# Adjacency in four row tiles behind X of graph 0, identity added in place, row statistics of six graphs one by one

### Which function is being tuned?

```python
h = jnp.maximum(_layernorm(x, axis=-1), 0.0)
x = x + _L0_gnn_ref(h, adj, ...)

def _L0_gnn_ref(features, A, W1, b1, g1, be1, W2, b2, g2, be2):
    A_norm = A + jnp.eye(n, dtype=A.dtype)
    deg = jnp.sum(A_norm, axis=0) + jnp.sum(A_norm, axis=1) - jnp.diagonal(A_norm)
    dinv = jax.lax.rsqrt(deg)
    A_hat = A_norm * dinv[:, None] * dinv[None, :]
    agg = jnp.einsum('nm,bmd->bnd', A_hat, features)
    x = agg.reshape(-1, d)
    h = jax.nn.relu(_batchnorm(x @ W1.T + b1, g1, be1))
    out = h @ W2.T + b2
    out = _batchnorm(out, g2, be2)
    return out.reshape(b, n, -1)
```

### What does the change do?

X of graph 0 and the identity are loaded first, then the transposed adjacency in four row tiles with a semaphore each. VectorE adds the identity into the diagonal block of each tile in place and sums the tile's rows; ScalarE, TensorE and GpSimd work tile by tile on A + I, so the separate diagonal buffer Dg and its two passes over matH and matL go. Since later stages need the raw adjacency, SyncE reloads the four diagonal blocks once the head no longer reads adjT. Row statistics (and loads of the first two graphs) are made for one graph at a time up to graph 5, in pairs from there; VectorE makes the low parts of matL 2 and 3 and of graphs 0 and 1, GpSimd those of matL 0 and 1; ScalarE copies dinvB. TensorE runs 12 products ahead of the sums and 6 behind them whose results nobody reads. In the eigenvalue start several semaphores become one counter (not shown).

```diff
...
-PAIRS = GRAPHS // 2
-
-LN_TILES = [2 * NT] * PAIRS + [NT] * (4 * OWN) + [1] * (NT * OWN) + [NT] * OWN
+SINGLES = 6
+X_GROUPS = [(b,) for b in range(SINGLES)] + [(b, b + 1) for b in range(SINGLES, GRAPHS, 2)]
+
+X_LOADS = [(b,) for b in range(OWN)] + [(b, b + 1) for b in range(OWN, GRAPHS, 2)]
+
+LN_TILES = [len(graphs) * NT for graphs in X_GROUPS] + [NT] * (4 * OWN) + [1] * (NT * OWN) + [NT] * OWN
...
-            if j < PAIRS:
-                both = ln_of(RSTD, j).rearrange("p (b t) -> p b t", b=2)
-                g.tensor_tensor(both, both, dinv.unsqueeze(1).to_broadcast([P, 2, NT]), ALU.mult).then_inc(ln_scale, 1)
+            if j < LN_L1:
+                graphs = len(X_GROUPS[j])
+                scale = ln_of(RSTD, j).rearrange("p (b t) -> p b t", b=graphs)
+                g.tensor_tensor(scale, scale, dinv.unsqueeze(1).to_broadcast([P, graphs, NT]), ALU.mult).then_inc(ln_scale, 1)
                 pool.wait_ge(ln_scale, j + 1)
...
-                    sp.dma_start(X[:] if j == 0 else XR[:, 2 * j - OWN:2 * j - OWN + 2], d["x"][:, 2 * j:2 * j + 2]).then_inc(x_in[j], 16)
-
-                sp.dma_start(adjT[:], d["adjT"]).then_inc(adjT_in, 16)
+                    first, last = X_LOADS[j][0], X_LOADS[j][-1] + 1
+                    sp.dma_start(X[:, first:last] if last <= OWN else XR[:, first - OWN:last - OWN], d["x"][:, first:last]).then_inc(x_in[j], 16)
+
+                x_load(0)
+                sp.dma_start(W[:, 0:1, :], d["blocks"][:, 0:1, :]).then_inc(w_ident, 16)
+                for m in range(NT):
+                    sp.dma_start(adjT[:, m, :], d["adjT"][:, m, :]).then_inc(adjT_in[m], 16)
                 sp.dma_start(COL[:], d["columns"]).then_inc(vec_in, 16)
-                sp.dma_start(W[:, 0:1, :], d["blocks"][:, 0:1, :]).then_inc(w_ident, 16)
-                x_load(0)
                 x_load(1)
+                x_load(2)
                 sp.dma_start(W[:, 1:EARLY_BLOCKS, :], d["blocks"][:, 1:EARLY_BLOCKS, :]).then_inc(w_early, 16)
-                x_load(2)
+                x_load(3)
+                x_load(4)
+
+                sp.wait_ge(mat_hi, NT)
+                sp.wait_ge(mat_lo_pool, 2)
+                sp.wait_ge(mat_lo_dve, 2)
+                sp.wait_ge(setup_sums, 1)
+                for m in range(NT):
+                    blk = slice(m * P, (m + 1) * P)
+                    sp.dma_start(adjT[:, m, blk], d["adjT"][:, m, blk]).then_inc(adj_in, 16)
                 sp.dma_start(adjN[:], d["adjN"]).then_inc(adj_in, 16)
-                for j in range(3, PAIRS):
+                for j in range(5, len(X_LOADS)):
...
-                    act.wait_ge(adjT_in, 16)
                     for m in range(NT):
+                        act.wait_ge(diag_ok, m + 1)
                         a.activation(matH[:, m, :], adjT[:, m, :], ACT.Copy).then_inc(mat_hi, 1)
 
                 def normalize(b):
 
                     if b >= 2:
                         act.wait_ge(lo_ok, b - 1)
-                    act.wait_ge(x_in[b // 2], 16)
-                    act_norm_relu(act, b // 2, NT * (b % 2), b, hn[:, b % 2]).then_inc(norm_ok, 1)
+                    act.wait_ge(x_in[load_of(b)], 16)
+                    j = group_of(b)
+                    act_norm_relu(act, j, NT * X_GROUPS[j].index(b), b, hn[:, b % 2]).then_inc(norm_ok, 1)
...
+                            act.wait_ge(setup_sums, 2)
+                            a.activation(dinvB[:], bank(7), ACT.Copy).then_inc(dinvB_ok, 1)
...
-                for m in range(2, NT):
+                pool_power(pool, 0)
+                for m in range(2):
                     pool.wait_ge(mat_hi, m + 1)
                     g.tensor_tensor(matL[:, m, :], adjT[:, m, :], matH[:, m, :].bitcast(F32), ALU.subtract).then_inc(mat_lo_pool, 1)
-                pool_power(pool, 0)
                 pool.wait_ge(deg_ok, 1)
                 g.tensor_tensor(dinv, deg, MHALF[:, 0:NT], ALU.pow).then_inc(dinv_ok, 1)
                 pool.wait_ge(dinv_ok, 1)
                 pool_scales(pool, 0)
-                low_part(0)
                 pool_rstd(pool, 1)
-                low_part(1)
+                pool_rstd(pool, 2)
+                pool_rstd(pool, 3)
                 low_part(2)
-                pool_rstd(pool, 2)
+                pool_rstd(pool, 4)
+                low_part(3)
+                pool_rstd(pool, 5)
                 for b in range(GRAPHS):
-                    if b + 3 < GRAPHS:
+                    if b and b + 3 < GRAPHS:
                         low_part(b + 3)
-                    if b % 2 == 1 and b // 2 + 3 < PAIRS:
-                        pool_rstd(pool, b // 2 + 3)
+                    if b % 2 == 1 and b // 2 + SINGLES < LN_L1:
+                        pool_rstd(pool, b // 2 + SINGLES)
                     m = b - S_SLOT
                     if 0 <= m < NT:
 
-                        pool.wait_ge(adj_in, 16)
+                        pool.wait_ge(adj_in, 16 * (NT + 1))
                         g.tensor_tensor(PB[:, m, :], adjN[:, m, :], adjT[:, m, :], ALU.add).then_inc(s_ok, 1)
...
-                    dve.wait_ge(x_in[j], 16)
-                    dve_moments(dve, j, lambda i: x_rows(2 * j + i // NT)[:, i % NT, :])
+                    dve.wait_ge(x_in[load_of(X_GROUPS[j][0])], 16)
+                    dve_moments(dve, j, lambda i: x_rows(X_GROUPS[j][i // NT])[:, i % NT, :])
...
+                def low_part(b):
+
+                    dve.wait_ge(hi_ok, b + 1)
+                    v.tensor_tensor(hnL[:, b % 2], hn[:, b % 2], hnH[:, b % 2].bitcast(F32), ALU.subtract).then_inc(lo_ok, 1)
+
                 def setup():
 
-                    dve.wait_ge(adjT_in, 16)
-                    step(v.reduce_sum(colsum, adjT[:], X_AXIS))
-                    dve.wait_ge(vec_in, 16)
-                    step(v.scalar_tensor_tensor(deg, colsum, 1.0, cols("adj_diag"), ALU.add, ALU.subtract))
                     x_moments(0)
                     dve.wait_ge(w_ident, 16)
                     for m in range(NT):
-                        last = v.tensor_tensor(Dg[:, m, :], adjT[:, m, m * P:(m + 1) * P], ident, ALU.add)
-                    last.then_inc(dg_ok, 1)
-                    for m in range(2):
-                        dve.wait_ge(mat_hi, m + 1)
-                        last = v.tensor_tensor(matL[:, m, :], adjT[:, m, :], matH[:, m, :].bitcast(F32), ALU.subtract)
-                    last.then_inc(mat_lo_dve, 1)
+                        blk = slice(m * P, (m + 1) * P)
+                        dve.wait_ge(adjT_in[m], 16)
+                        v.tensor_tensor(adjT[:, m, blk], adjT[:, m, blk], ident, ALU.add).then_inc(diag_ok, 1)
+                        dve.wait_ge(diag_ok, m + 1)
+                        last = v.reduce_sum(colsum[:, m:m + 1], adjT[:, m, :], X_AXIS)
+                    step(last)
+
+                    dve.wait_ge(vec_in, 16)
+                    step(v.scalar_tensor_tensor(deg, colsum, -1.0, cols("adj_diag"), ALU.add, ALU.subtract))
                     dve.wait_ge(setup_sums, 1)
                     v.tensor_tensor(deg, deg, bank(6)[:, 0:NT], ALU.add).then_inc(deg_ok, 1)
-                    v.tensor_copy(rowsum, bank(6)[:, 0:NT]).then_inc(rowsum_ok, 1)
-                    dve.wait_ge(mat_lo_dve, 1)
-                    dve.wait_ge(dg_ok, 1)
-                    dve.wait_ge(mat_lo_pool, NT - 2)
-                    diagonal(lambda m: Dg[:, m, :], mat_lo)
+                    v.tensor_scalar(rowsum, bank(6)[:, 0:NT], -1.0, None, ALU.add).then_inc(rowsum_ok, 1)
+                    for m in range(2, NT):
+                        dve.wait_ge(mat_hi, m + 1)
+                        v.tensor_tensor(matL[:, m, :], adjT[:, m, :], matH[:, m, :].bitcast(F32), ALU.subtract).then_inc(mat_lo_dve, 1)
+                    x_moments(1)
                     high_part(0)
-                    x_moments(1)
+                    low_part(0)
+                    x_moments(2)
                     high_part(1)
-
-                    dve.wait_ge(setup_sums, 2)
-                    v.tensor_copy(dinvB[:], bank(7)).then_inc(dinvB_ok, 1)
-                    x_moments(2)
+                    low_part(1)
+                    x_moments(3)
...
                     high_part(2)
+                    x_moments(4)
                     for b in range(GRAPHS):
                         if b + 1 < GRAPHS:
                             aggregated(b + 1)
                         if b + 3 < GRAPHS:
                             high_part(b + 3)
-                        if b % 2 == 0 and b // 2 + 3 < PAIRS:
-                            x_moments(b // 2 + 3)
+                        if b == 0:
+                            x_moments(5)
+                        if b % 2 == 0 and b // 2 + SINGLES < LN_L1:
+                            x_moments(b // 2 + SINGLES)
...
+                    dve.wait_ge(adj_in, 16 * (NT + 1))
                     diagonal(lambda m: adjT[:, m, m * P:(m + 1) * P], adj_lo)
...
+                def keep_warm(ps, products, moving=ident):
+
```

(71 more changed lines are left out.)

### What did one profiled run look like?

The page is one execution under the profiler, slowest core; times in us unless marked ns, Lnnn a source line. Parts: engine busy times, 40 slices in busy tenths (PEclk is TensorE's granted clock), DMA queues, the critical chain, the costliest instruction groups (busy, mean ns, idle before and its releaser), DMA issues.

```text
span 358.9 us, 4893 instructions; the slowest of 8 cores (354.6 to 358.9 us)
## 1 busy us (share of the span) xinstructions
PE 314.3 (88%) x1611; PEld 222.9 (62%) x1611; DVE 222.1 (62%) x751; ACT 193.8 (54%) x424; POOL 86.9 (24%) x128
## 2 busy tenths in 40 slices
PE   2689999999889997999889999799988879978882
PEld 2656666666543345784567888586767645766742
DVE  2876877846568668232434555843266775799766
ACT  3066666665478845344552556453163156988740
POOL 0655676552000002000001010200020250045542
PEclk9999999999999999899999999899999988999997
DMA  6999100000000000000000000000000056400001
GB/s 172 297 297 337 65 0 1 3 0 0 0 2 0 1 0 1 2 0 0 2 0 0 0 3 0 2 0 0 2 2 0 2 124 132 97 3 0 3 3 58
DMA packets 4681, 14.43 MB, mean 40 GB/s; under 512 B 816, under 2 KB 1456, under 8 KB 4272
## 3 DMA queue, kind: packets, MB, share of 16 engines
q1 hardware_dynamic: 4656, 14.12, 13.9%
HBM read 10.45 MB, written 0.52 MB: 31 GB/s over the span
## 4 chain that ended last, share of the span: by engine, by line
PE 71%; DVE 15%; ACT 4%; issue 3%; POOL 3%; DMA 3%; SPq 0%; DVEq 0%; ACTq 0%; POOLq 0%
PE PS L1308 8%; PE PS L414 8%; PE PS L1293 8%; PE PS L1364 7%; PE PS L350 6%; PE PS L352 6%; PE PS L351 6%; PE PS L366 4%; PE PS L1377 3%; DMA X<-in_x 3%; DVE ST L306 2%; PE PS L1525 2%; POOL RSTD L320 2%; PE PS L1476 2%; PE PS L358 2%
## 5 line engine op out<-in xcount | busy, mean ns | idle before, releaser
L414 PE MATMUL PS<-powers 128*128 128x512 f32 x176 | 53.6, 436 | 7.5 <-DVE powers L471 4.0
L320 POOL TENSOR_TENSOR RSTD<-VE,MHALF 128x4 f32<-128x4 f32 (+2 forms) x26 | 28.4, 1092 | 116.4 <-DVE NMEAN L315 116.4
L414 PEld LDWEIGHTS PS<-powers 128*128 128x128 f32 x176 | 32.7, 196 | 20.0 <-issue 5.4
L350 PE MATMUL PS<-mats,hnL 128*128 128x512 f32 x88 | 41.7, 474 | 1.6 <-POOL hnL L744 1.4
L614 ACT ACTIVATE GA<-PS,GB 128x128 f32<-128x128 f32 (+3 forms) x72 | 27.4, 425 | 29.0 <-PE PS L1377 16.6
L351 PE MATMUL PS<-mats,hnH 128*128 128x512 f32 x88 | 35.0, 398 | 0.0
L352 PE MATMUL PS<-mats,hnH 128*128 128x512 f32 x88 | 35.0, 397 | 0.0
L339 ACT ACTIVATE hn<-XR,NBIAS,RSTD 128x128 f32<-128x128 f32 x56 | 22.9, 483 | 21.1 <-POOL NBIAS L329 21.1
L929 DVE BATCH_NORM_STATS2 bst<-H 128x6 f32<-128x512 f32 x32 | 20.6, 686 | 19.2 <-ACT H L570 19.2
L1293 PE MATMUL PS<-aggS,W 128*128 128x512 f32 x64 | 30.0, 593 | 0.0
L1308 PE MATMUL PS<-hr,W 128*128 128x512 f32 x64 | 28.8, 605 | 0.0
(11 more groups left out here) (245 smaller groups left out, 612.6 us busy)
## 6 DMA issues: line engine op xcount, KB each, us to landing
XR<-in_x SPq DMA_DIRECT2D x7, 512.0 KB, 15.7
W<-in_blocks SPq DMA_DIRECT2D x1, 3008.0 KB, 29.2
powers<-qk SPq DMA_DIRECT2D x12, 128.0 KB, 2.4
mats<-qk SPq DMA_DIRECT2D x12, 128.0 KB, 2.4
adjT<-in_adjT SPq DMA_DIRECT2D x1, 1024.0 KB, 6.3
adjN<-in_adjN SPq DMA_DIRECT2D x1, 1024.0 KB, 14.0
ROW<-in_rows SPq DMA_DIRECT2D x1, 704.0 KB, 20.7
X<-in_x SPq DMA_DIRECT2D x1, 512.0 KB, 9.3
```

The costliest lines, as they stand in the source:

```text
L320: g.tensor_tensor(ln_of(RSTD, j), ln_of(VE, j), MHALF[:, 0:LN_TILES[j]], ALU.pow).then_inc(ln_rstd, 1)
L350: t.matmul(ps, low[:, m, :], matH[:, m, :], start=start and m == 0, stop=False)
L414: last = t.matmul(bank(EIG[n % 2]), eig_src(s)[:, m, r * P:(r + 1) * P], eig_src(s)[:, m, :], start=m == 0, stop=m == NT - 1)
```

### How long did it take before?

| | |
|---|---|
| time, median of 3 runs | 361.35 us (360.88 to 361.49) |
| profiled execution: time, span of its slowest core | 360.68 us, 358.9 us |
| spans of the eight cores | 354.6 to 358.9 us |
| busy: PE, DVE, ACT, POOL | 88%, 62%, 54%, 24% |
| chain that ended last: PE, DVE, ACT, issue, POOL, DMA | 71%, 15%, 4%, 3%, 3%, 3% |
| moved by DMA in the first five slices of 9 us, GB/s | 172 297 297 337 65 |

### What happened to the run time?

The kernel needs nearly the same time, 0.41% less.

The kernel takes 359.5 us, median of 7 runs (358.38 to 360.92), against 360.94 us before (360.68 to 361.49): ratio 0.9959, 95% interval 0.9941 to 0.9978. It is faster by 0.4%, some 1.4 us, and not by 8.5 us. The prediction of 352.8 us, with its range of 350.3 to 355.3, misses the time. The trace of the change is of its longest execution, 360.92 us.

A forecast was written before the change was run, and what follows sets the result against it. TensorE was taken to bound the first pass, whose start the head sets. Head terms summed to 14.1 us, aggregations led to 19.6, 9.5 us earlier; less 1 us for gaps, 8.5 us gained: 352.8 us, between 350.3 and 355.3.

The forecast's parts named there:

- the frame: First pass: TensorE bounds it with almost no idle time, so bringing its first products forward shortens the kernel one for one.
- loads that cost their bytes: Head: X of graph 0 and the identity, 0.32 MB at 297 GB/s, delay the adjacency 1.3 us, to 8.3 us.
- a TensorE that stands ready: Head: last-quarter column sums take 1.7 us, or 0.9 if warm-up products shorten matmuls; first aggregation follows at 14.1 us.
- the sums of the last tile: Head: only the last quarter of the column sums remains behind the landing, 1.7 us or about 0.9 with short matmuls.
- started the first aggregation when the low part of graph 0 is ready: Head: cast and low part, about 1.1 us, are the last term before the first aggregation at 14.1 us.
- the 1.01 that the forecast read: Head: the dinv power was to take 1.01 us, one term of the sum to 14.1 us.
- the forecast's 5.5: Head: two aggregations, 12 products of some 0.23 us each, lead from 14.1 to 19.6 us, the first L0_W1 product.
- reserve of 1 us: First pass: 1 us taken off the 9.5 us gain for gaps, leaving 8.5 us.
- strongest way to a slower end: Small packets delay the adjacency; crowded VectorE and GpSimd orders open gaps at every first-pass graph: 362.5 us; slower, chance 0.03.

### Why was the prediction wrong?

The direction was right, and so was the frame: the end of the first pass is set by its start, and TensorE is busy without a gap behind it, before and after: from the first product with L0_W1 to the end of the last one of the pass it takes 66.9 us on each of the eight cores, before as after. The size was wrong. The first product with L0_W1 was to come 9.5 us earlier than the 29.14 us of the slowest core, at 19.6; on the mean of the eight cores it comes 1.1 us earlier, at 27.65 in place of 28.75. The main cause of the small gain is that the head is hardly shorter, for two reasons: TensorE works off the sums at its lower clock and takes up graph 0 late, behind products of its own list (4.1 us), and the adjacency is late (3.2 us), behind the loads put ahead of it and by its own four transfers. The forecast had summed loads that cost their bytes and a TensorE that stands ready, at its higher clock, for each result. The 8.05 us between forecast and trace are, in order (means of the traces; 0.2 us in all are left out, in steps that the forecast had right):

1. **Loads ahead of the adjacency, and the tiles behind them: 3.2 us.** The forecast let X of graph 0 and the identity delay the last tile by 1.3 us, by their bytes, to 8.3 us, and had its diagonal done at 8.6; it landed at 10.9 and its diagonal is done at 11.8. Of this 1.4 us are the loads ahead: with both ahead of one unsplit transfer the adjacency landed at 9.7 us in place of 6.8. In the kernel before, X alone put ahead cost 1.3 us and the identity alone 1.4 us, for 64 KB in short runs; in each case SyncE issued the adjacency 0.44 us later, which the forecast had put at nothing. The Trainium skill, page "DMA: Bandwidth & Descriptors", section "Measured", says that transfers under 64 KB are dominated by their descriptors and gives 0.95 us for one of 64 KB in another mode of issue; the 1.4 us here agree in direction. Another 1.2 us are the split: the last of four transfers landed that much later than the one transfer (0.7 to 1.2 over four kernels with tiles). The rest, 0.6 us, is VectorE's list: diagonal and row sum take about 0.93 us per tile, so that tiles landing together queue up, and 11 of the 32 diagonal blocks took 0.47 to 1.09 us in place of 0.28, all of them begun while GpSimd subtracted.

2. **Column sums at the lower clock: 2.0 us.** The forecast gave the sums of the last tile 0.9 us behind its diagonal; they end 2.9 us behind it. On the slowest core TensorE stood idle for 3.6 us before the second tile, its granted clock went from 1.00 to 0.50, and the 24 sums left took 5.28 us. With products put in so that it did not stand idle there, 24 sums took 2.74 us, and on the mean the sums ended 1.8 us behind the diagonal. So about half of the 2.0 us is shown to be the clock's; how the other half, which stayed with the products put in, divides between these and the tiles that land together was not separated. The Trainium skill, page "TensorE: Matmul & The Clock Gate", section "HAM oscillation", describes an engine that waits for loads and starts the next products at half rate; the trace agrees, with 0.22 us against 0.11 per instruction (5.28 / 24 and 2.74 / 24). So the 12 products ahead of the sums raise a level that is gone when it is wanted: leaving out all 18 idle products gave 357.3 us, against 358.2 without the last 6 alone, intervals overlapping.

3. **Products that stand ahead of graph 0 in TensorE's own order: 2.1 us.** The forecast started the first aggregation when the low part of graph 0 is ready. It was ready at 20.0 us, 1.1 us earlier than before, and TensorE took it up at 22.1, 0.8 us later than before. Broadcast of dinv, row sums and six idle products wait for dinv and then take 2.05, 1.87 and 2.40 us at the lower clock on the slowest core. Without the six idle products the kernel took 358.2 us, 1.3 less, and graph 0 waited 0.4 us.

4. **dinv: 0.6 us.** GpSimd's power took 1.46 us in place of the 1.01 that the forecast read from the trace of before, now that VectorE subtracts matL 2 and 3 in the same moment (1.28 us). The other waits between the engines make up the rest. The Trainium skill, page "GPSIMD Engine Reference", section "Key points", says that GpSimd shares its SBUF interfaces with VectorE's instructions of two SBUF inputs; the two lengthened kinds of instruction here are such pairs. For VectorE's diagonal blocks the trace agrees, since each of the 11 ended 0.15 us behind the end of GpSimd's subtraction; for the power it is not shown.

What did come: graph 1 no longer waits for statistics of two graphs, and both aggregations run at the higher clock. From the first aggregation to the first product with L0_W1 it is 5.6 us in place of 7.5 (6.1 without the six idle products), and the forecast's 5.5 was right. That 1.9 us, less the 0.8 us by which the aggregations start later, is the whole gain at that point. The row tiles by themselves pay as well: with one transfer in their place the kernel took 362.1 us, beside 361.0 before the change.

The reserve of 1 us taken for gaps inside the first pass was not used; there were none. The strongest way to a slower end, a gap at every graph, did not occur, but its first half, a late adjacency, did.

Left open: one execution cannot be held against the medians to better than about 1 us. From the first product with L0_W1 to the end it took 327.6 us on the mean of the cores before and 328.1 after, and between 327.7 and 328.8 in the other traces, with more or fewer stretches at the lower clock behind 130 us. Why the number of those stretches varies was not tested. Nearly all of that spread lies behind the first pass; that its start moves everything behind it one for one is shown up to the end of the pass and no further. Nor was it tested why 64 KB in short runs cost 1.4 us when eight cores load at once, or why four transfers land later than one.

### What carries over to other kernels?

Before a load is put ahead of the one that the head waits for, price it by a landing measured with and without it, not by its bytes: here 64 KB in short runs cost as much as 256 KB. For a product that is to start earlier, read not only when its operand is ready but what stands ahead of it in TensorE's list and at which clock that runs. Ask of idle products that are to hold the clock whether a wait follows them before the work that they are for, and what stands behind them: here 12 ahead of a wait bought nothing that the time shows, and 6 just ahead of the critical product cost more than they gave.

### What did the runs show of the hardware?

The granted clock of the trace can read 1.00 where TensorE is at its lower level: before the change the 32 instructions of the sums ran at 0.217 us each (6.96 / 32) under a PEclk of 1.00, after it at 0.22 under 0.50. The trace of core 5 before the change has no record of the clock ahead of 22.9 us, and its views read 1.00 there. Durations of like products tell the level; so the mean clock of a core before and after (0.974 and 0.956 on the slowest ones) is no measure of what the clock costs. Before the change, core 5, the stretch of the sums:

```profile
8.30:15.30 7.00, 6.96 (x32) 6.90 (x32) 6.19 (x24) 2.12 (x4) 3.07 (x3) 1.00 1.00 275
```

And the clock can fall on an engine that the profile shows busy without a gap: with products put in ahead of and behind the sums, TensorE was busy from 1.02 us on, and after 24 sums of one column each the granted clock still went from 1.00 to 0.50 at about 12.5 us.

A VectorE addition of two operands in SBUF, the on-chip memory, that began while GpSimd subtracted two others waited here until GpSimd was done: of the 32 diagonal blocks on the eight cores the 11 that took 0.47 us and more all ended some 0.15 us behind the end of such a subtraction, while those begun 0.1 us ahead of one took 0.28. After the change, core 5, where GpSimd ends at 12.97 and VectorE's lengthened block at 13.12 (12.48 + 0.64):

```profile
11.56 0.28 DVE L894 TENSOR_TENSOR adjT<-adjT,W 128x128 f32<-128x128 f32 x1
11.66 1.31 POOL L787 TENSOR_TENSOR mats<-adjT,mats 128x512 fp32r<-128x512 f32 x1 [3.77 <-ACT mats L560]
...
12.48 0.64 DVE L894 TENSOR_TENSOR adjT<-adjT,W 128x128 f32<-128x128 f32 x1
```
